# Wide layer: where the four feed-forward pieces stand among the attention's products

## The edit

Piece 0 of the feed-forward branch is computed before the first row of maxima, where 14 filler products stood; pieces 1, 2 and 3 take the places of 0, 1 and 2, and the place of piece 3 after the loop is empty. The queries of pair 2 (bank 0) wait until VectorE has read piece 0. The last two projections are reordered, so that the projection of the last pair closes the accumulation. ScalarE and VectorE get piece 0 ahead of their loops.

```diff
@@ TensorE @@
                 if c > 1:
                     pe.wait_ge(sig["ql"], 1 if c == 2 else c)
+                if c == 2:
+                    pe.wait_ge(sig["ff"], 1)
                 mm(bank(q_bank(c), 0, S), weight("xq")[:, c * P:c * P + P], XNT[:], start=True, stop=True).then_inc(sig["xq_ps"], 1)
...
-            def wide_out(c):
+            def wide_out(c, last=False):
                 pe.wait_ge(sig["oT"], c + 1)
-                mm(bank(7, 0, S), weight("xo")[:, c * P:c * P + P], OT[:, c, :], start=False, stop=False, skip_group_check=True)
+                mm(bank(7, 0, S), weight("xo")[:, c * P:c * P + P], OT[:, c, :], start=False, stop=last, skip_group_check=True).then_inc(
+                    sig["y_ps" if last else "out_ps"], 1)
 
             def wide_ff(i):
 
-                if i == 0:
+                if i == 1:
                     pe.wait_ge(sig["ql"], NP)
                 elif i == 2:
                     pe.wait_ge(sig["xmax"], 4 * NP)
-                else:
-                    pe.wait_ge(sig["ff"], 1 if i == 1 else 2)
+                elif i == 3:
+                    pe.wait_ge(sig["ff"], 2)
...
-            keep_warm(("first_row", 0), 6)
+            wide_ff(0)
             wide_row(0)
             for c in range(NP):
...
                 if c + 2 < NP:
                     wide_q(c + 2)
                 else:
-                    wide_ff(c + 2 - NP)
+                    wide_ff(c + 3 - NP)
                 wide_scores(c, 2)
                 wide_scores(c, 3)
                 if 0 < c < NP - 1:
                     wide_max_pair(c + 1, 2)
                 elif c:
-                    wide_ff(2)
+                    wide_ff(3)
...
-            wide_ff(3)
             wide_sums(NP - 1)
             wide_weigh(NP - 1)
             wide_ff_out(0)
             wide_ff_out(1)
+            wide_ff_out(2)
             wide_out(NP - 2)
-            wide_ff_out(2)
-            wide_out(NP - 1)
             wide_ff_out(3)
+            wide_out(NP - 1, last=True)
@@ ScalarE @@
             wide_high(1)
+            wide_tanh(0)
             wide_row(0)
...
-                            wide_tanh(c + 2 - NP)
+                            wide_tanh(c + 3 - NP)
...
-            wide_tanh(2)
             wide_tanh(3)
```

More of the change, by code:

```diff
@@ L1009, in wide_ff_out @@
                 pe.wait_ge(sig["ff"], i + 1)
-                ins = mm(bank(7, 0, S), weight("ff2")[:, i * P:i * P + P], FF[:, i, :], start=False, stop=i == FFC - 1, skip_group_check=True)
-                if i == FFC - 1:
-                    ins.then_inc(sig["y_ps"], 1)
+                ins = mm(bank(7, 0, S), weight("ff2")[:, i * P:i * P + P], FF[:, i, :], start=False, stop=False, skip_group_check=True)
             first_wide_q(0)
```

## What the kernel has to compute

```python
xn = layer_norm(x, ln_g, ln_b); cn = layer_norm(context, cln_g, cln_b)
q = (xn @ Wq).reshape(b, n, HEADS, DIM_HEAD).transpose(0, 2, 1, 3) * scale   # 16 heads of 64, n = 256
k, v = split(cn @ Wkv)                                                       # 512 keys, shared by the heads
attn = jax.nn.softmax(q @ k.T, axis=-1)
out = (attn @ v) @ Wo
ff = xn @ Wff1                                                               # 128 -> 1024
h, gate = (ff[..., :512], ff[..., 512:])
out = out + jax.nn.silu(gate) * h @ Wff2
```

## Baseline

| what | value |
|---|---|
| time, median of 3 runs | 187.98 us (187.4 to 188.02) |
| the profiled execution's own time | 187.26 us |
| its span (slowest core; all cores 184.9 to 185.5) | 185.5 us |
| PE busy over the span | 165.5 us, 89% |
| DVE busy | 136.6 us, 74% |
| ACT busy | 100.5 us, 54% |
| POOL busy | 92.7 us, 50% |
| PE busy from 122.0 to 145.0 us of the span | 22.87 of 23.00 us |
| DVE busy in the same stretch | 20.30 of 23.00 us |

### Its profile

The page is one execution under the profiler, slowest core; times in us unless marked ns, Lnnn a source line. Parts: engine busy times, 40 slices in busy tenths (PEclk is TensorE's granted clock), DMA queues, the critical chain, the costliest instruction groups (busy, mean ns, idle before and its releaser), DMA issues.

```text
span 185.5 us, 4361 instructions; the slowest of 8 cores (184.9 to 185.5 us)
## 1 busy us (share of the span) xinstructions
PE 165.5 (89%) x1629; PEld 103.7 (56%) x1629; DVE 136.6 (74%) x356; ACT 100.5 (54%) x229; POOL 92.7 (50%) x131
## 2 busy tenths in 40 slices
PE   6997969688999979999998787999999999998990
PEld 4476656454754557756877533544454556753580
DVE  7777574739778976897567884888988877859804
ACT  3167785342591473774733568677668743036720
POOL 8945744799523711000002527977877879038302
PEclk9999999999999999999999999999999999999997
DMA  5999999200000000000000000000000000000000
GB/s 101 246 214 275 348 337 347 95 5 0 4 4 0 0 0 5 0 0 4 0 4 4 0 0 0 5 0 0 0 5 0 0 0 4 0 0 2 4 0 28
DMA packets 2182, 9.45 MB, mean 51 GB/s; under 512 B 241, under 2 KB 1010, under 8 KB 1906
## 3 DMA queue, kind: packets, MB, share of 16 engines
q1 hardware_dynamic: 2018, 9.05, 16.9%
q10 hardware_dynamic: 144, 0.13, 0.3%
HBM read 9.05 MB, written 0.13 MB: 49 GB/s over the span
## 4 chain that ended last, share of the span: by engine, by line
PE 66%; DVE 19%; ACT 8%; issue 3%; POOL 2%; POOLq 0%; ACTq 0%; DVEq 0%
PE PS L979 7%; PE PS L969 4%; PE PS L562 4%; PE PS L522 3%; PE PS L970 3%; PE PS L477 3%; DVE NMP L1845 2%; PE PS L571 2%; PE PS L994 2%; PE PS L1105 2%; PE PS L493 2%; DVE NMW L2254 2%; PE PS L951 2%; PE PS L466 2%; PE PS L526 2%
## 5 line engine op out<-in xcount | busy, mean ns | idle before, releaser
L2254 DVE TENSOR_REDUCE NMW<-PS 128x1 f16<-128x512 f32 x32 | 20.7, 686 | 6.2 <-PE PS L951 5.7
L1234 ACT ACTIVATE AREA<-PS,LN_LIFT 128x512 f32<-128x512 f32 (+1 forms) x24 | 14.6, 632 | 18.1 <-PE PS L526 10.9
L1463 ACT ACTIVATE AREA<-PS,LN_LIFT 128x512 f32<-128x512 f32 x32 | 20.3, 684 | 6.7 <-PE PS L970 4.6
L1725 POOL TENSOR_TENSOR VP<-VP,AREA 128x512 f32<-128x512 f32 x16 | 20.3, 1271 | 6.0 <-ACT AREA L1463 5.2
L1845 DVE TENSOR_REDUCE NMP<-PS 128x4 f16<-128x512 f32 (+2 forms) x24 | 14.4, 626 | 4.7 <-PE PS L494 4.6
L1581 POOL TENSOR_TENSOR SM<-SM,powm 128x1 f32<-128x1 f32 (+1 forms) x11 | 6.6, 600 | 20.8 <-DVE SM L1786 20.8
L1580 POOL TENSOR_TENSOR SM<-SM,powm 128x1 f32<-128x1 f32 x2 | 1.1, 548 | 30.4 <-DVE SM L1786 30.4
L979 PE MATMUL PS<-AREA,VX 128*64 128x256 f32 x128 | 15.5, 384 | 0.0
L2270 DVE RECIPROCAL V<-PS 128x256 f32<-128x256 f32 x8 | 14.1, 1758 | 1.1 <-PE PS L988 0.8
L1721 POOL TENSOR_TENSOR VP<-AREA 128x512 f32<-128x512 f32 x8 | 10.1, 1267 | 7.7 <-ACT AREA L1463 7.6
L969 PE MATMUL PS<-AREA,KHL 128*128 128x512 f16 x32 | 12.3, 385 | 1.7 <-ACT AREA L1456 1.7
(11 more groups left out here) (379 smaller groups left out, 431.1 us busy)
## 6 DMA issues: line engine op xcount, KB each, us to landing
W<-in_w SPq DMA_DIRECT2D x1, 3460.0 KB, 28.2
W<-in_w SPq DMA_DIRECT2D x1, 1888.0 KB, 19.2
AREA<-in_convrows SPq DMA_DIRECT2D x1, 768.0 KB, 12.2
AREA<-in_w SPq DMA_DIRECT2D x1, 512.0 KB, 7.9
R<-in_rows SPq DMA_DIRECT2D x1, 512.0 KB, 8.8
W<-in_w SPq DMA_DIRECT2D x1, 416.0 KB, 12.7
W<-in_w SPq DMA_DIRECT2D x1, 283.0 KB, 28.9
W<-in_w SPq DMA_DIRECT2D x1, 259.0 KB, 4.6
```

What stands on the lines that cost most here:

```text
L1234: f(PN[:, n % RING, 0:HG * nq], bank(4 + n % 2, 0, HG * nq), func, scale=scale, bias=bias).then_inc(*did("p"))
L1463: f(PX[:, c % 2, kt, :], bank(3 + (NK * c + kt) % 2), ACT.Exp, scale=float(XD) ** -0.5, bias=LN_LIFT[:]).then_inc(*did("px"))
L1725: g_.tensor_tensor(XS[:, c % 2], XS[:, c % 2], PX[:, c % 2, kt], ALU.add).then_inc(*did("xadd" if kt == NK - 1 else None))
L2254: v.tensor_reduce(NMW[:, c, m:m + 1], bank(1 + n % 2 if n else 3), AX.X, ALU.max, negate=True).then_inc(*did("xmax"))
```

## Timing with the edit

New time over old: 1.0075, so slower.

| | before | after |
|---|---|---|
| time, median of 10 runs | 187.35 us | 188.86 us |
| ratio after / before, 95% interval | | 1.0075 (1.0058 to 1.0092) |
| the profiled execution's own time | 187.26 us | 188.86 us |
| span of the slowest core | 185.5 us | 187.1 us |
| PE / DVE / ACT / POOL busy | 165.5 / 136.6 / 100.5 / 92.7 us | 166.8 / 136.9 / 100.7 / 92.6 us |

The changed kernel is slower by 0.75%, 1.4 us.

What follows compares the result with a forecast made beforehand. Bound: a ring of dependences through ScalarE's query copy at the wide layer's start, full TensorE later. 1.35 - 0.06, about 1.3 us later: 189.3 us; 188.4 if partly absorbed, 190.0 with VectorE contention, 187.1 on the other side; slower 0.68.

Steps and rivals of the forecast that it cites:

- The wait and its size: Start of wide layer: pair 2's query products wait on bank 0 until VectorE finishes piece 0; cost about 1.35 us.
- No slack behind it: Behind ScalarE's query copy: exponentials, row, next scores and maxima move with it; no slack, because TensorE is full later.
- the ring: Start of wide layer: ring of dependences through ScalarE's copy of a query pair, its exponentials, row of maxima, scores.
- Piece 0 itself is free at the start: Start: the first piece replaces 14 fillers occupying 0.94 us, so its products cost nothing; its tanh fits before the row copy.
- Nothing to be won at the end: Ahead of the last sums: 0.86 us leaves TensorE, but GpSimd's conversion holds the sums; only about 0.06 us won.
- The step that missed: Pair 2's query products were taken at 0.70 us; the sum held no term for the clock.

## Review

### Why the prediction was right, and what it did not see

The main cause of the loss is one wait. The changed kernel took 188.86 us against 187.35 (ratio 1.0075, 1.0058 to 1.0092), because the query products of pair 2 share PSUM bank 0 with piece 0 and waited until VectorE had read it. They started 1.50 us later than before, counted on each core from ScalarE's copy of the first row of maxima, which the change does not move, and the layer ended 1.48 us later on the cores that kept the full clock. Below, times within a core are counted from that copy.

- **The wait and its size.** The prediction put it at about 1.35 us: VectorE reaches piece 0 only where its next maxima stood, needs two operations of 0.42 us, and the products follow. Measured were 1.42 us of idle TensorE and ScalarE's copy 1.46 us later. The two operations took 0.46 us from start to start rather than 0.42, and 0.14 us passed between the second and the products; these gaps were left out of the sum. The kernel before with nothing but a similar wait put in (for VectorE's third maximum of pair 1) started those products 1.31 us late and ended the layer 1.29 us late.
- **No slack behind it.** The prediction found none: the exponentials, the row and the next scores follow ScalarE's copy, and later TensorE is full (22.87 of 23.00 us busy from 122 to 145 us). That holds: the copy of the queries was 1.46 us late and the last sums, 48 us on, 1.48 us. The full engine is the reason only for the later part. From 112 to 114 us TensorE of the kernel before (core 2) was busy for 1.16 of 2.00 us, and there the delay went along the ring: the next row copy started at 113.65 us instead of 112.22, and the scores behind it at 114.28 instead of 112.84.
- **Piece 0 itself is free at the start.** With the queries of pair 2 in bank 7, so that they don't wait, and with 14 fillers that keep TensorE busy, all eight cores of the profiled execution took 55.60 to 55.62 us from first row to finished layer, as before, and the time was 187.32 against 187.36 us. VectorE's 0.84 us and ScalarE's tanh cost nothing there. This is what separates the wait from the work.
- **Nothing to be won at the end.** The prediction allowed 0.06 us of the 0.86, since the last sums had started 0.06 us after the end of GpSimd's conversion, its last operation on these sums. Measured: 0.00 us. TensorE idles 0.87 us where piece 3 stood; 15 filler products put there left the time at 188.95 us (188.86 without them); and with one of GpSimd's adds for the last pair left out of the changed kernel, 0.95 us came off the layer. So TensorE was busy up to the last sums, but the 0.86 us of piece 3 covered a wait for GpSimd. There is another side to it: behind the last sums in TensorE's list stand the products that weigh the values of the last pair (1.89 us), which need the exponentials, done at 155.13 us on core 2 of the changed kernel, and nothing of GpSimd. Whether they could fill the idle time if they were put ahead of the sums was not run.
- **The step that missed: the clock was not in the sum.** The prediction took TensorE's products at the durations of before. On four of eight cores the granted clock fell behind the 1.42 us of idle time (0.57 in the stretch from 110 to 112 us), the query products took up to 1.19 us instead of 0.67, and the layer 0.4 to 0.5 us more. That this did little to the forecast is luck: in the profiled execution it moved the total little, because cores at full clock that had started the layer 0.6 us later ended nearly as late: spans were 187.0 us on core 6 at full clock and 187.1 on core 5. Idle time of TensorE had this second price here, and it should have stood among the terms.

The predicted 189.3 us stands on a time before of 187.98 us, the median of three runs; ten runs gave 187.35, so 0.6 us of the forecast time came from its starting point. The difference of 1.3 us that was forecast is inside the measured interval, 1.1 to 1.7 us.

### What to carry to other kernels

Before work is moved into a gap of one engine, follow the buffer that it borrows: the price is set not by the products (free here) but by when the slowest reader of the bank is done, and by who writes there next. Work taken from the busiest engine at the end of a stage wins only down to the moment at which another engine's result arrives that the next work needs; look at the end of that result, here 0.06 us before the last sums, and not at the busy share. And compare cores from one event to another inside each core: on cores at full clock it gave 0.02 us of spread, where ten times of the kernel before spread from 186.88 to 188.56 us.

### What the runs showed of the hardware

Removing 0.71 us of TensorE's products from a stretch that already had gaps cost a core up to 1.46 us. In the kernel before with its residual's products moved to the next pair and the queries of pair 2 in bank 7, TensorE of core 3 was busy 1.06 and 1.15 us of the two 2 us stretches from 110 to 114 us, with 1.36 us of idle time in one piece (0.96 in the kernel before); on three of eight cores the clock then fell to 0.50, and the score products took 0.63 us each instead of 0.38. The other five cores ran the same program at full clock and lost nothing, so which core pays differs within one execution, but the slowest of eight sets the time: at least one core had a mean clock of 0.990 or less in all ten executions, against 8 of 24 of the kernel before, and the time was 188.21 against 187.70 us.

With 14 filler products of together 0.96 us at the place of those products (in the changed kernel with its wait taken out), no core's clock fell in that stretch of the profiled execution, and over ten executions 3 of 80 cores had a mean clock of 0.990 or less, against 27 of 80 without the fillers.

In the changed kernel the clock fell behind 1.42 us of idle time on four of eight cores. Two profiled kernels with the same start, one with fillers at the end and one with GpSimd's add left out, had it on one core and on none, so 5 of 24 cores in all; behind the 1.24 us of the kernel with the wait alone it was one of eight. 0.50 and 1.00 are the two levels, 1.2 and 2.4 GHz; shares between, such as 0.57 or 0.80, are stretches that hold both. The Trainium skill, "TensorE: Matmul & The Clock Gate", Part 1, says that the clock of the array is gated between two levels by how busy TensorE has recently been. The traces agree: behind partly idle stretches a core had 0.50 from 114 to 116 us, where TensorE was busy throughout, and 1.00 before the idle time. The same part says that the moment at which the clock rises varies from run to run; here cores differed in one execution of one program, in whether their clock fell at all.

VectorE took piece 0 in its place in the list, at 109.16 us on core 2, though the tanh that it needs had been done since 106.30 us (start 105.92 us, 0.38 us long); in between VectorE worked the maxima and the low halves that stand ahead in its list. The Trainium skill, "TensorE: Matmul & The Clock Gate", Part 1, "Architectural detail: the array is 16× 32×32, not 1× 128×128", calls VectorE's queue strictly first in, first out; the trace agrees, as 2.86 us passed with the input ready.
